# Making POOL wait for its own gathered rows at every second batch of edges

## What was changed

Before every batch with an even number, POOL waits until all eight gathers of the batch before, which it issued itself, have landed. The semaphore and the value are those that DVE waits for.

```diff
@@ -543,6 +543,7 @@
     stray_full, stray_out = sem("strays_summed"), sem("strays_copied")
+    RUN = 2
     P1, P2 = 1, PT + 5
@@ -602,6 +603,8 @@
         @block.gpsimd
         def _(pool):
             for b in range(1, NB):
+                if b % RUN == 0:
+                    pool.wait_ge(g_in[(b - 1) % 2], 16 * EK * ((b - 1) // 2 + 1))
                 if b >= 2:
                     pool.wait_ge(added, b - 1)
                 gather(k, pool, b, b % 2)
```

## The computation

```python
def _L0_gnn_ref(x, edge_index, edge_attr, ...):
    src, dst = (edge_index[0], edge_index[1])
    msg = jax.nn.relu(x[src] + edge_attr)
    agg = jnp.zeros_like(x).at[dst].add(msg)
    h = x + agg
    ...
xn = _layernorm(x, axis=-1)
x = x + _L0_gnn_ref(xn, edge_index, edge_attr_256, ...) + _L0_mix_ref(xn[None], ...)[0]
x = x + _L0_ffn_ref(_layernorm(x, axis=-1)[None], ...)[0]
```

## Baseline

| what | value |
|---|---|
| median of 3 runs | 2445.01 us (2444.68 to 2448.4) |
| the profiled execution | 2442.19 us, span 2440.3 us |
| PE, DVE, ACT, POOL busy | 1826.9, 1232.7, 795.8, 1192.5 us |
| gathers of the edge stage on POOL | 832, 857.8 us busy |
| first and last gather start | 71.01 us, 1215.03 us |
| granted PE clock over the span | 0.842 of full speed |

### Profiler output for the unedited kernel

One profiled execution on the slowest core, in us unless ns is written; L12 is line 12 of the kernel. 1 busy time (PEld: TensorE's weight loads), 2 busy tenths in 40 slices (PEclk: granted clock), 3 DMA queues, 4 the chain that ended last, 5 costly groups with the idle time before them and its releaser, 6 DMA issues. The chain is left out here.

```text
span 2440.3 us, 36231 instructions
## 1 busy us (share of the span) xinstructions
PE 1826.9 (75%) x10110; PEld 1460.7 (60%) x10111; DVE 1232.7 (51%) x3939; ACT 795.8 (33%) x1670; POOL 1192.5 (49%) x1123
## 2 busy tenths in 40 slices
PE   3376766667677788787869877634199999999992
PEld 3355555555455555555558766524188888888882
DVE  7455555555556655555535446633145544544541
ACT  3122222222122222222224546222144444444441
POOL 1677777777777777777600002257612222222221
PEclk8588888887788888888889986556599999999996
DMA  7566665666566666666654006679422232222224
GB/s 236 181 215 209 197 212 191 212 211 196 189 214 221 206 208 220 206 205 215 201 155 125 0 11 193 171 185 269 118 40 43 48 47 44 43 49 46 43 43 123
DMA packets 186340, 362.47 MB, mean 149 GB/s; under 512 B 41376, under 2 KB 135581, under 8 KB 172807
## 3 DMA queue, kind: packets, MB, share of 16 engines
q1 hardware_dynamic: 99308, 199.22, 24.7%
q0 software_dynamic: 74144, 155.59, 24.2%
q10 hardware_dynamic: 12795, 6.60, 1.4%
HBM read 292.91 MB, written 74.69 MB: 151 GB/s over the span
## 5 line engine op out<-in xcount | busy, mean ns | idle before, releaser
L187 POOL DMA_INDIRECT gathered<-xn_rows,src_table x832 | 857.8, 1031 | 291.6 <-issue 264.1
L793 PE MATMUL bank<-edge_attr,dst_select 128*128 128x256 f32 x1664 | 542.3, 497 | 296.5 <-ACT edge_attr L721 296.5
L793 PEld LDWEIGHTS bank<-edge_attr,dst_select 128*128 128x128 f32 x1664 | 419.0, 258 | 417.1 <-ACT edge_attr L721 335.1
L612 DVE TENSOR_SCALAR dst_select<-iota_window,dst_partition 128x128 f32<-128x128 f32 x832 | 265.2, 320 | 335.6 <-DMA gathered<-xn_rows,src_table 280.8
L1807 PE MATMUL bank<-rowsT_parts,expert_weights 128*128 128x256 f16 x3564 | 408.6, 273 | 10.3 <-issue 6.4
L1774 POOL DMA_INDIRECT output_rows<-expert_out,token_index x108 | 167.4, 1550 | 474.8 <-DVE token_index L1927 446.0
L1807 PEld LDWEIGHTS bank<-rowsT_parts,expert_weights 128*128 x3564 | 346.2, 98 | 59.0 <-issue 18.3
L721 ACT ACTIVATE edge_attr<-edge_attr 128x2048 f32<-128x2048 f32 x104 | 198.2, 1906 | 467.5 <-DVE edge_attr L623 467.5
L623 DVE TENSOR_TENSOR edge_attr<-gathered,edge_attr 128x256 f32<-128x256 f32 x832 | 350.6, 422 | 0.0
L1820 PE MATMUL bank<-expert_weights,gated_parts 128*128 x1836 | 209.3, 273 | 0.6 <-DVE gated_parts L1922 0.6
L1914 DVE SCALAR_TENSOR_TENSOR gated<-bank,silu 128x512 f32<-128x512 f32 x216 | 120.7, 559 | 162.7 <-ACT silu L1852 161.7
(11 more groups left out here) (274 smaller groups left out, 2024.7 us busy)
## 6 DMA issues: line engine op xcount, KB each, us to landing
edge_attr<-in_edge_attr SPq DMA_DIRECT2D x104, 1024.0 KB, 5.3
dispatched_rows<-empty_row SPq DMA_DIRECT2D x2, 7410.0 KB, 36.1
rows<-dispatched_rows SPq DMA_DIRECT2D x55, 260.0 KB, 2.7
gathered<-xn_rows,src_table POOLq DMA_INDIRECT x832, 3.3
raw_weights<-in_L_ffn_w SPq DMA_DIRECT2D x16, 640.0 KB, 5.2
out<-output_rows SPq DMA_DIRECT2D x1, 6250.0 KB, 22.1
rows_in<-xn_rows SPq DMA_DIRECT2D x48, 128.0 KB
rows_in<-in_x SPq DMA_DIRECT2D x48, 128.0 KB
```

What stands on the lines that cost most here:

```text
L187: pool.indirect_dma_start(out=k.GA[h][:, e, :], out_offset=None, in_=k.xn_d[:, :], in_offset=bass.IndirectOffsetOnAxis(ap=k.src[:, b, e:e ...
L612: dve.tensor_scalar(SEL[b % 3][:, e, :], k.iota[:, :], k.dstp[:, b, e:e + 1], None, ALU.is_equal)
L793: last = pe.matmul(WINP[b % 2][:, 0:C], SEL[b % 3][:, e, :], EA[b % 3][:, e, :], start=e == 0, stop=e == EK - 1)
```

## A guess before measuring

The prediction took POOL's gathers to bound the edge stage, with nothing hiding the waits: 2445 us plus 110 us for 51 waits, less 15 us given back, made 2540 us, range 2508 to 2575 us.

## Measured

The kernel now needs 2.9% more time.

| | before | with the waits |
|---|---|---|
| median of 8 runs | 2445.36 us | 2516.76 us (2512.47 to 2523.29) |
| ratio | | 1.0292, 95% interval 1.028 to 1.0304 |
| span of the profiled execution | 2440.3 us | 2512.7 us |

A forecast was written before the change was run, and what follows sets the result against it.

The forecast's parts named there:

- POOL sets the pace.: Edge stage: POOL's 832 gathers, 857.8 us busy and 264.1 us of issue, make 1122 us, about 10.8 us per batch.
- the other engines have slack: Edge stage: VectorE, ScalarE and TensorE follow the gathers; only 13 gathers in the second half waited for VectorE, 20.0 us.
- 3.4 us from the last issue to POOL's release: Before 51 batches POOL waits for landing; less the usual 1.25 us, each wait stops it about 2.15 us, 110 us altogether.
- 15 us are given back: Edge stage: a slower POOL no longer meets the waits for VectorE, worth 20.0 us; 15 us taken off.
- VectorE's adds would slow the same share of the gathers: Edge stage: the adds start on the same landing as before, so they go on slowing the same share; no time change counted.
- If POOL's pace were held by full queues, the pauses would be won back.: Strongest counter-case: full descriptor queues or busy DMA engines set POOL's pace; time stays about 2445 us; within 0.2% chance 0.04.

## Afterwards

### Why the prediction was right

**The main cause.** POOL, which issues the gathers one after the other and paces the stage, stood idle 51 times until its own last rows had landed. The next gather then began 3.17 us (mean) after the last one instead of 1.25 us: 51 x 1.92 = 98 us, which the trace shows as 113.7 us of waits for the gathered rows, 98.4 us of it above the usual 0.3 us before each gather. Of this, about 27 us came back, and the kernel took 71.4 us more (2516.76 against 2445.36 us). The stages behind the message sum took as long as before (1191.6 and 1191.2 us). With the same 51 waits placed two gathers further on, so that POOL had work while the rows landed, the kernel took 2446.14 us, 1.0001 of the time of before, and the waits lasted 21.9 us above the usual 0.3 us each, in place of 98.4. So neither the wait as an instruction nor the order that it enforces has a price that the timed runs show; the price is the part of the landing time for which POOL has nothing to do.

**"POOL sets the pace."** Right, and more so in the first half of the stage (batches up to 52). With the waits in the first half alone the kernel took 46.3 us more, with those in the second half alone 28.0 us, though these held POOL longer (53.9 us against 48.9). The statement that the other engines have slack was too strong for the second half. There VectorE waited for TensorE in 39 batches, 154.9 us, and POOL waited 13 times for VectorE, 20.0 us; with the change the first fell to one wait of 6.8 us, and the second to two idle times of the usual 0.3 us.

**"3.4 us from the last issue to POOL's release."** The right mechanism, a little too large: measured 3.17 us, so each wait stopped POOL for 1.92 us and not 2.15, and all 51 for 98 us where the prediction had 110. Of the two readings on which it could rest, the 2.96 us from the timeline of one batch was nearer to the median of 3.01 than the 3.5 us that the trace gives as the median landing of a gather in the second half. That median is over all gathers, and a wait needs the last one of its batch. In the first half of the kernel before, the third and fourth gather landed 4.6 us (mean) after their start and the last one 2.8; in the second half the last one took 3.4. The record of a gather on POOL lasts 0.95 us and says nothing of its landing: the Trainium skill, page "Perfetto Trace Analysis", section "DMA Instruction — SWDGE (GPSIMD)", has it that the profiler ends such a record when the descriptors are generated and not when the data has moved. The trace agrees: a record ended at 727.86 us, and VectorE got the rows at 729.66.

**"15 us are given back."** Too small: about 27 us were. The prediction counted the waits for VectorE, which really gave back 16.1 us (20.0 less 13 x 0.3). It left out the lag at the end of the stage, from the start of the last gather to the start of the next stage, which fell from 34.0 to 26.6 us, 7.4 us. And it said that VectorE's adds would slow the same share of the gathers, which was the step that failed: the gathers' busy time fell from 857.8 to 850.5 us, 7.3 us, and 340 gathers instead of 361 ran beside an add. A gather begun in the midst of the adds takes about 1.29 us instead of 0.95. After a wait POOL begins its batch at the same landing as the adds, and its first gather, though it runs beside them, takes no longer than one alone (0.94 us). In the free-running first half the excess is 0.7 to 0.8 us for a batch; in a batch that begins together with the adds it is 0.5 us (1.09 and 1.29 us for its second and third gather). The other way, POOL's idle time for no visible reason, "issue" in the profile, grew by 4.1 us beyond the usual 0.3 us for each gather; it lies in seven longer idle times, of which more below. The sum: 98.4 - 16.1 - 7.4 - 7.3 + 4.1 = 71.7 us. The two errors, waits priced 12 us too high and 12 us too little given back, push the sum the same way, so that 2540 us was 23 us too high, within its range of 2508 to 2575.

**"If POOL's pace were held by full queues, the pauses would be won back."** It did not happen. After a wait the gathers start again every 1.25 us, with 0.94 to 0.95 us for each that no add slows; the shorter lag and the lost waits for VectorE come from the engines behind POOL, and the 7.3 us of shorter gathers from the adds beside them, not from a queue that had emptied. But some of POOL's idle time does come back when a wait stands in the right place: with the 51 waits before the odd batches instead of the even ones the kernel took 2496.07 us, 20.7 us less than the change, at the same waits for rows (113.6 us against 113.7). Seven idle times of 1.1 to 4.1 us in the kernel before and the changed one, each before the second gather of every fourteenth batch, all odd ones, shrank to 0.64 us when POOL had paused just before the first. What fills them was not found. That a pause there hides them is shown; that the whole 20.7 us come from them is not: the profiled executions put 17.1 us there (issue above 0.3 us each, 23.1 against 6.0).

**The price does not add up by a rule of three.** With a wait before every batch, 102 waits, the kernel took 2582.2 us, 136.7 us more than before. The second 51 waits cost as much waiting as the first (101 us against 98), but gave back other things: 12.1 us of slowed gathers and 17.8 us of those idle times.

### What to carry to other kernels

An engine that issues transfers and paces a stage should not wait for its own transfers unless it has other work between the issue and the wait. The price of a wait is the time from the last issue to the release, less the issues that stand between, here 3.17 - 1.25 us. With two more gathers in between the 51 waits fell from 98.4 to 21.9 us, and the kernel took no longer than without them. To price such a wait, measure from the start of the last issue to the start of the consumer that waits for the landing, not to the end of the issuing record. Then look at every half of the stage by itself for what a slower pace-setter gives back: its waits for the consumer, the consumers' lag at the end, and instructions that a neighbour slows.

### What the runs showed of the hardware

- POOL shows an idle time of 1.1 to 4.5 us before every 112th gather (the second of batches 15, 29, ... 99) in the five kernels where it runs without a pause there, and 0.64 us in the two with a pause one gather earlier. It goes by the number of gathers and not of instructions: the changed kernel has 51 instructions more (36282 against 36231) and shows it at the same seven gathers. The cause is open.
- Gathers begun in the midst of VectorE's adds took about 1.29 us (at most 1.38) instead of 0.95 us, with the waits and without. What a batch of eight loses depends on where its gathers fall in the 4.3 us of VectorE's adds: 0.76 us in the free-running first half, 0.5 us where gathers and adds begin together. From batch 1 on, the kernel before has 463 gathers with no add beside them, and none took more than 0.96 us; the 361 others took 1.14 us in the mean. The Trainium skill, page "GPSIMD Engine Reference", section "1. Specifications", says that GpSimd shares its SBUF interfaces with VectorE, with contention when a VectorE instruction has two SBUF inputs. The add of gathered rows and edge attributes is such an instruction, and the trace agrees with its 1.29 us. No run here took the adds away.
- Rows landed later after their issue in the second half of the stage. With the change, POOL's restart came 3.07 us after the last gather's start in the first half and 3.28 us in the second. When POOL first went on for two more gathers, it still had to wait for the rows at 20 of 25 waits of the second half, and at one of 26 of the first; in that kernel the last gather before a wait landed 4.2 us (mean) after its start in the second half, and 2.9 us in the first. Why is open.
